# Later exponentials, later sums, and an earlier split of the first value weights in an eight-core attention, SSM and MoE kernel

**Profile.** How to read it: one execution, slowest core, us unless ns; L and a number is a source line. 1 busy time by engine, 2 the same in 40 slices (tenths; PEclk the granted TensorE clock), 3 DMA queues, 4 the chain that set the end, 5 groups by cost and what they waited for, 6 DMA issues and landing times.

```text
span 182.3 us, 3669 instructions; the slowest of 8 cores (179.2 to 182.3 us)
## 1 busy us (share of the span) xinstructions
PE 169.3 (93%) x1421; PEld 156.3 (86%) x1421; DVE 122.0 (67%) x226; ACT 111.1 (61%) x239; POOL 38.5 (21%) x48
## 2 busy tenths in 40 slices
PE   5979999929999999999999999999969999999991
PEld 5869899929999999999999999999969997996550
DVE  0459899674668677797767786778967725674541
ACT  2259878716865768657776758676574520595630
POOL 2152029733000600230050006003500011141100
PEclk9999999996999999999999999999999999999999
DMA  5995399843000030030004000200200791000000
GB/s 127 209 289 189 91 336 339 313 166 135 8 4 0 14 133 0 0 120 27 0 0 149 0 2 2 74 0 4 61 11 0 253 365 76 0 4 2 4 0 7
DMA packets 5524, 16.01 MB, mean 88 GB/s; under 512 B 772, under 2 KB 1796, under 8 KB 5124
## 3 DMA queue, kind: packets, MB, share of 16 engines
q1 hardware_dynamic: 5332, 15.46, 26.4%
q10 hardware_dynamic: 176, 0.33, 0.5%
HBM read 15.76 MB, written 0.03 MB: 87 GB/s over the span
## 4 chain that ended last, share of the span: by engine, by line
PE 67%; DMA 9%; SPq 7%; DVE 5%; POOL 5%; issue 3%; ACT 1%; DVEq 0%; ACTq 0%
PE sc_ps L463 15%; PE pv_ps L463 10%; DMA wout<-in_wout_t 7%; PE sc_ps L380 6%; PE sc_ps L382 5%; PE sc_ps L381 5%; SPq L278 4%; POOL wout L348 3%; PE misc_ps L407 3%; DMA wqk_sb<-in_wqk 3%; PE sc_ps L512 2%; PE sc_ps L720 2%; PE sc_ps L606 2%; PE tr_ps L443 1%; PE misc_ps L414 1%
## 5 line engine op out<-in xcount | busy, mean ns | idle before, releaser
L380 PE MATMUL sc_ps<-qk_hi,ctxT_hi 128*128 128x256 f32 x128 | 41.3, 323 | 0.8 <-DVE qk_lo L923 0.8
L382 PE MATMUL sc_ps<-qk_hi,ctxT_lo 128*128 128x256 f32 x128 | 36.3, 284 | 0.0
L381 PE MATMUL sc_ps<-qk_lo,ctxT_hi 128*128 128x256 f32 x128 | 36.1, 282 | 0.0
L380 PEld LDWEIGHTS sc_ps<-qk_hi,ctxT_hi 128*128 128x128 f32 x128 | 24.5, 191 | 2.0 <-DVE qk_lo L923 1.7
L326 POOL TENSOR_TENSOR wvo_hi<-wvo_sb,zero 128x640 fp32r<-128x640 f32 x7 | 10.1, 1449 | 76.0 <-PE tr_ps L382 71.9
L381 PEld LDWEIGHTS sc_ps<-qk_lo,ctxT_hi 128*128 128x128 f32 x128 | 24.4, 191 | 0.3
L382 PEld LDWEIGHTS sc_ps<-qk_hi,ctxT_lo 128*128 128x128 f32 x128 | 24.2, 189 | 0.0
L747 ACT ACTIVATE s_even<-sc_ps,pen 128x256 f32<-128x256 f32 x48 | 19.6, 479 | 4.7 <-PE sc_ps L382 4.4
L747 ACT ACTIVATE s_odd<-sc_ps,pen 128x256 f32<-128x256 f32 x48 | 19.8, 484 | 4.0 <-PE sc_ps L382 3.9
L935 DVE TENSOR_TENSOR upper<-upper,s_even 128x512 f32<-128x512 f32 x18 | 15.0, 832 | 5.3 <-ACT s_even L747 4.8
L935 DVE TENSOR_TENSOR upper<-upper,s_odd 128x512 f32<-128x512 f32 x18 | 14.4, 801 | 4.9 <-ACT s_odd L747 4.7
(11 more groups left out here) (240 smaller groups left out, 327.1 us busy)
## 6 DMA issues: line engine op xcount, KB each, us to landing
w_sb<-in_w SPq DMA_DIRECT2D x1, 3072.0 KB, 12.4
w_sb<-in_w SPq DMA_DIRECT2D x1, 2992.0 KB, 22.8
wvo_sb<-in_wvo SPq DMA_DIRECT2D x8, 320.0 KB, 2.9
wqk_sb<-in_wqk SPq DMA_DIRECT2D x7, 320.0 KB, 3.4
win<-in_win_t SPq DMA_DIRECT2D x1, 1288.0 KB, 15.2
ctxT_raw<-in_ctx_t SPq DMA_DIRECT2D x4, 256.0 KB, 8.6
wout<-in_wout_t SPq DMA_DIRECT2D x1, 512.0 KB, 12.0
wqk_sb<-in_wqk ACTq DMA_DIRECT2D x1, 320.0 KB, 4.4
```

The source lines that it names most:

```text
L380: nc.tensor.matmul(dst, w_hi, x_hi, start=begins, stop=False)
L381: nc.tensor.matmul(dst, w_hi, x_lo, start=False, stop=False)
L382: return nc.tensor.matmul(dst, w_lo, x_hi, start=False, stop=ends)
```

**Old kernel.**

| what | value |
|---|---|
| time, median of 3 runs | 185.95 us |
| the profiled execution's own time | 184.05 us |
| its span, slowest core (core 5) | 182.3 us |
| spans of cores 0, 1, 2, 3 | 179.4, 179.2, 181.8, 181.1 us |
| spans of cores 4, 5, 6, 7 | 179.6, 182.3, 180.2, 180.0 us |
| TensorE busy (PE) | 169.3 us, 93% |
| VectorE busy (DVE) | 122.0 us, 67% |
| ScalarE busy (ACT) | 111.1 us, 61% |
| GpSimd busy (POOL) | 38.5 us, 21% |
| chain that ended last, share of TensorE | 67% |

**Reference program.**

```python
x = x + xattn(layernorm(x), ctx, mask, Wq, Wk, Wv, Wo)
x = x + ssm(layernorm(x), ...)       # in_proj, conv, SSD scan, gated RMS norm, out_proj
x = x + moe(layernorm(x), ...)       # 16 experts, top 2, H = 176

def xattn(h, c, mask, Wq, Wk, Wv, Wo):   # h: 128 x 256, c: 2048 x 128, 16 heads, 8 kv heads, head size 128
    q, k, v = h @ Wq, c @ Wk, c @ Wv     # a pair of q heads shares one k and one v
    s = where(mask, q @ k.T / sqrt(128), -inf)
    return (softmax(s) @ v) @ Wo
```

**Change tried.** Each pair's four pieces of exponentials are taken at banks 4 and 6 of the next slot and banks 0 and 2 of the one after, where before all four stood in the next slot; the shifts move to banks 3, 5, 6 and, in the slot after, 1. The context sums start 2 chunks later (4 in place of 6 behind slot 1), so 28 chunks in place of 26 are left for the tail. On TensorE the projection of q moves from bank 3 to 4, the fold of k from 4 to 6, the projection of v from 1 to 2, the output projection from 3 to 4 and the turn of the context from 6 to 7. GpSimd does the first split of wvo ahead of its wait for wout and the four scalings. No operation is added or taken away.

```diff
--- before.py
+++ after.py
@@ -31,7 +31,6 @@
 NB = S // BANK
 NKV = 8
 PIECE = 4
-SHIFT_AT, EXP_AT = ((2, 3, 4, 6), (3, 4, 5, 6)), ((3, 4, 5, 7), (4, 5, 6, 7))
 CTX = P + 1
 WQK = KT * 2 * P + P
 WVO = P + 2 * D
@@ -338,6 +337,8 @@
                                pattern=[[1, G], [-1, G]], channel_multiplier=0).then_inc(const_ok, 1)
 
             for i in range(NKV):
+                if 1 <= i:
+                    split_wvo(i - 1)
                 if i == 1:
 
                     pool.wait_ge(vec_in, 48)
@@ -346,8 +347,6 @@
                     pool.wait_ge(wout_in, 16)
                     for j in range(NJ):
                         pool.tensor_scalar(wout[:, j], wout[:, j], normw[:, j:j + 1], 1.0, ALU.mult, ALU.mult).then_inc(wout_ok, 1)
-                if 1 <= i:
-                    split_wvo(i - 1)
             pool.wait_ge(ahead_exp, 1)
             pool.tensor_tensor(a_rate[:], a_rate[:], minus_one[:], ALU.mult).then_inc(ahead_exp, 1)
             pool.wait_ge(ahead_exp, 2)
@@ -430,8 +429,8 @@
             def turn_top(i):
 
                 pe.wait_ge(topped, i + 1)
-                if i >= 3:
-                    pe.wait_ge(outT_ok, i - 2)
+                if i >= 2:
+                    pe.wait_ge(outT_ok, i - 1)
                 for h in range(2):
                     last = nc.tensor.transpose(turned_ps[:, h * P:(h + 1) * P], top[:, h * P:(h + 1) * P], ident[:])
                 last.then_inc(top_ps, 1)
@@ -516,30 +515,34 @@
                 for b in range(2 * NB):
                     bank_scores(i, b)
                     if i >= 2:
-                        if b == 1 and i >= 3:
-                            project_v(i - 3)
-                        if b == 6:
+                        if b == 2:
+                            if i >= 3:
+                                project_v(i - 3)
+                            spread_top(i - 1)
+                        if b == 6 and i < LAST:
+                            fold_k(i + 1)
+                        if b == 7:
                             turn_context(i - 2)
-                        if b == 2:
-                            spread_top(i - 1)
                         context_sums(1)
                         if b == 1:
                             turn_top(i - 1)
                         context_sums(1)
-                    if i == 1:
-                        if b == 2:
+                        if b == 4:
+                            if i < LAST:
+                                project_q(i + 1)
+                            if i >= 3:
+                                project_out(i - 3)
+                    else:
+                        if b == 2 and i == 1:
                             turn_top(0)
-                        if b == 3:
+                        if b == 3 and i == 1:
                             spread_top(0)
-                    if i < LAST:
-                        if b == (1, 3)[i > 0]:
+                        if b == (1, 3)[i]:
                             project_q(i + 1)
-                        if b == (3, 4)[i > 0]:
+                        if b == (3, 4)[i]:
                             fold_k(i + 1)
-                    if b == 3 and i >= 3:
-                        project_out(i - 3)
                 if i == 1:
-                    context_sums(6)
+                    context_sums(4)
 
             pe.wait_ge(const_ok, 1)
             keep_clock(tr_ps[:, 1], WARM_START)
@@ -557,14 +560,13 @@
                 slot(i)
 
 
-            context_sums(3)
+            context_sums(4)
+            turn_top(LAST)
             project_v(LAST - 2)
-            context_sums(1)
-            turn_top(LAST)
             context_sums(2)
             spread_top(LAST)
             project_out(LAST - 2)
-            context_sums(4)
+            context_sums(6)
             fold_wvo()
             context_sums(4)
             turn_context(LAST - 1)
@@ -807,20 +809,27 @@
 
             for i in range(NKV):
                 for b in range(2 * NB):
-                    if b == (4, 6)[i > 0] and i < LAST:
-                        high_qk(i + 1)
-                    if b == 7 and i >= 2:
-                        high_outT(i - 2)
+                    if b == 0 and i >= 3:
+                        high_outT(i - 3)
+                    if b == 4 and i == 0:
+                        high_qk(1)
                     copy_scores(i, b)
-                    if b == 1 and i >= 3:
+                    if b == 2 and i >= 3:
                         high_v(i - 3)
                     if b == (3 if i == 1 else 2) and i >= 1:
                         take_below(i - 1)
-                    if b == (1, 3)[i > 0] and i < LAST:
+                    if b == (1, 3, 4)[min(i, 2)] and i < LAST:
                         take_q(i + 1)
-                    if i >= 1 and b in EXP_AT[i == 1]:
-                        exponentials(i - 1, PIECE * EXP_AT[i == 1].index(b), PIECE)
+                    if b == (5, 6)[i > 1] and 1 <= i < LAST:
+                        high_qk(i + 1)
+                    if i >= 1 and b in (4, 6):
+                        exponentials(i - 1, PIECE * (b // 2 - 2), PIECE)
+                    if i >= 2 and b in (0, 2):
+                        exponentials(i - 2, PIECE * (b // 2 + 2), PIECE)
+            high_outT(LAST - 2)
+            exponentials(LAST - 1, 2 * PIECE, PIECE)
             high_v(LAST - 2)
+            exponentials(LAST - 1, 3 * PIECE, PIECE)
             take_below(LAST)
             for k in range(4):
                 exponentials(LAST, 2 * k, 2)
@@ -994,24 +1003,29 @@
                     low_qk(0)
             for i in range(NKV + 1):
                 if i >= 1:
+                    raise_top(i - 1, 7)
+                    pair_top(i - 1)
                     if i >= 3:
                         low_outT(i - 3)
-                    raise_top(i - 1, 7)
-                    pair_top(i - 1)
                     pair_max(i - 1)
                 if i == NKV:
                     break
                 for b in range(1, 7):
-                    if b == (4, 6)[i > 0] and i < LAST:
+                    if b == 4 and i == 0:
+                        low_qk(1)
+                    raise_top(i, b)
+                    if b == 1 and i >= 2:
+                        shift_scores(i - 2, 3 * PIECE, PIECE)
+                    if b == 2 and i >= 3:
+                        low_v(i - 3)
+                    if b == 5 and i >= 2:
+                        take_context(i - 2)
+                    if b == (5, 6)[i > 1] and 1 <= i < LAST:
                         low_qk(i + 1)
-                    raise_top(i, b)
-                    if b == 1 and i >= 3:
-                        low_v(i - 3)
-                    if b == 4 and i >= 2:
-                        take_context(i - 2)
-                    if i >= 1 and b in SHIFT_AT[i == 1]:
-                        shift_scores(i - 1, PIECE * SHIFT_AT[i == 1].index(b), PIECE)
-
+                    if i >= 1 and b in (3, 5, 6):
+                        shift_scores(i - 1, PIECE * (3, 5, 6).index(b), PIECE)
+
+            shift_scores(LAST - 1, 3 * PIECE, PIECE)
             low_v(LAST - 2)
             for k in range(3):
                 shift_scores(LAST, 2 * k, 2)
```

**Outcome.** Change in run time: +0.67%.

The changed kernel takes 186.43 us (median of 20 runs) beside 185.53 us for the kernel before on the same chip: a ratio of 1.0067, interval 1.0040 to 1.0094. It is slower, by a little.

What follows compares the result with a forecast made beforehand. The prediction took TensorE to bound the middle slots (16.99 of 17.00 us busy). From 185.95 us it took off 2.3 us for the slowest core, counted 0 for slots and tail, and gave 183.7 us, range 181.4 to 186.2.

Steps and rivals of the forecast that it cites:

- TensorE is the bound in the middle slots, so moving exponentials, shifts and sums takes nothing off them: Middle slots: TensorE busy 16.99 of 17.00 us and every matmul kept, so the change was to gain nothing there.
- The early split takes the long wait for wqk, the projection weights, away: Early on core 5: wqk issued over 10 us sooner, so of TensorE's 3.3 us wait only 1 us stays.
- clock term: Core 5 after the wqk wait: granted clock of 0.89 over 14 us, costing an estimated 1.5 us more.
- The wait for the low part of the context behind slot 7 goes, waits of about that size come elsewhere, 0 in the sum: After slot 7: the 1.4 us outT_lo wait goes, similar waits come at the last maximum's turn and output projection; net 0.
- The slowest core moves only to the level of the others: Whole kernel: the best other cores span 179.2 us, so the slowest moves only to about 180, gaining 2.3 us.
- The other side: Slots and tail: VectorE or ScalarE late, 0.4 us in six slots, tail loses 2 us; 186.5 us, no own chance given.
- the 3.8 us that core 5 was to gain: Early on core 5: about 3.8 us expected from the shorter wqk wait and the clock after it.

**Why the prediction was wrong.**

**Main cause.** The new order of the work on TensorE, ScalarE and VectorE makes TensorE wait more, and nothing is gained against it. With GpSimd's old order put back into the changed kernel, the cores at a granted clock of 0.98 or more still take 182.7 us beside 180.0 of the kernel before; GpSimd's new order alone costs them nothing. Of the 3.4 us that a typical core loses,

- 1.2 us are lost in four middle slots, which grow from 16.88 to 17.17 us. Both orders have a collision there: GpSimd's split of the value weights stretches one maximum on VectorE from 0.68 to 1.96 us. With the change this happens one bank later and right ahead of a full queue that ends in the low part of the next pair's folded queries, for which TensorE then waits 0.7 us a slot. With the splits cut to 8 columns the slot is 16.1 us in the new order and 16.0 in the old. This part is shown by experiment.
- 0.8 us are lost ahead of them. TensorE waits 0.9 to 1.3 us for the first pair's exponentials, which are now taken later; on no core did it wait for exponentials before. This is read from rows; the stretch varies by up to 2 us from core to core.
- 1.3 us are lost between the last pair's folded queries and the end of the attention: two chunks of sums moved there (0.89 us) and longer waits (0.38 us), read from rows and not isolated.

So the collision is not the whole cause: with the splits of pairs 2 to 6 short in both kernels, those of the first two left whole, the new order is still 2.1 us a core slower (177.75 beside 175.65 us), and nearly all of that lies ahead of the middle slots and behind them.

**"TensorE is the bound in the middle slots, so moving exponentials, shifts and sums takes nothing off them": the step that failed.** The forecast took 16.99 of 17.00 us busy for a full engine, and put the change in the slots at 0. TensorE was not full: with the collision gone the same matmuls fit into 16.0 us. Its matmuls overlap and their ends are modelled, so the small gaps ahead of them count as busy; in one slot of the kernel before, the weight loads wait 0.19 us for the low part of the queries and 0.18 us for the maximum, while the matmuls show no idle time. The Trainium skill (Trainium Kernel Development and Optimization, § Performance Expectations) calls matmul busy time a bad metric since matmuls are pipelined, and names the busy share of weight loads instead. The traces agree: of 17 us the loads filled 16.38 before and 16.00 after, and 16.95 in the changed kernel with short splits (the stretch, us, then the busy time of PE, PEld, DVE, ACT and POOL, the clock, the DMA share and GB/s):

```profile
85.00:102.00 17.00, 17.00 (x149) 16.95 (x148) 12.14 (x20) 12.49 (x27) 0.40 (x2) 1.00 0.13 40
```

VectorE (13.03 us of 17 before) was far from full as well, so neither engine was a bound alone. My reading is that a loop of waits through both set the slot, and the place of the slow maximum in it set its length.

**"The early split takes the long wait for wqk, the projection weights, away": right as a mechanism, and empty as a gain.** The load was issued at 21.46 in place of 35.60 us and one core waited 1.3 us for it, where three had waited up to 3.3. But the early split runs beside the maxima of slot 0, four of which take 5.09 us in place of 3.08, and every core waits 2.2 to 2.6 us at TensorE's first transposition of the maximum, where none of before waited over 0.6. On its own this part of the change left a core at 179.3 us beside 179.8, and at 179.85 beside 180.0 in a second set. The sum had 2.3 us of gain for it; it missed the term that stands against it. Its clock term, an estimated 1.5 us after the wait on core 5, was nearer: the slot there took 18.0 us in place of 16.9.

**"The wait for the low part of the context behind slot 7 goes, waits of about that size come elsewhere, 0 in the sum": mis-sized.** The waits there were 1.80 us in place of 1.42, so nearly that, but the 0.89 us for two chunks of sums that the change moves to that place were left out. The stretch is 1.3 us longer.

**"The slowest core moves only to the level of the others": a half-truth that hid the size.** The others were thought to stay at about 180 us. They went to 182.9, while the slowest, without its 3.3 us for wqk, went only from 182.3 to 184.1 in the profiles. So a loss of 3.4 us on a typical core shows as 0.7% in the time of the slowest.

The other side was named as the less likely case: VectorE or ScalarE late for a bank in each slot, 0.4 us in six slots, and a tail longer by 2 us, which gave 186.5 us. It had the places right, VectorE late once a slot (0.3 us each) and the tail (1.3 us), but it took the later exponentials for the reason, and without the split they delay no slot from pair 4 on. That 186.5 lies so close to the measured 186.43 us is luck: 2.4 us for the slots and 2 for the tail were each too large, and they give 186.5 only against the 3.8 us that core 5 was to gain (185.95 - 3.8 + 4.4), a gain that no run showed.

**What to carry to other kernels.**

Before moving work between slots, look in the timeline for one operation that takes two or three times as long as its like, and for what GpSimd does meanwhile; then ask which wait stands behind that operation in the new order, since an order that only shifts the collision towards a late-needed result loses. Do not take a busy share near 100% on TensorE for proof that the other engines' order is free: look at the waits of its weight loads, and compare the start times of the same matmul in two slots. When an experiment removes a suspected cause, run it on both kernels, and see whether the difference between them goes and not only whether each gets faster. Where the time is that of the slowest of several cores, compare the spans of all, as a rare wait on one core hides what all the others lose.

**What the runs showed of the hardware.**

A maximum of two SBUF tiles, 128x512 in float32, takes 0.68 us on VectorE alone and 1.96 us when it begins just after a GpSimd operation of 1.55 us does; it then ends 0.55 us after GpSimd's does. It goes the other way too. In slot 7 of the kernel before, the split's first operation begins at 126.00, inside a shift that began at 125.77, and takes 2.10 us where it takes 1.25 elsewhere; the maximum behind it takes 1.18 us, and the next shift 2.04 where it takes 1.22 elsewhere. Not every VectorE operation is held up. Between those two, with the split's second operation running from 128.18 to 130.06, the one that scales the context has an input in PSUM and takes its usual 0.42 us:

```profile
128.77 0.42 DVE L966 TENSOR_TENSOR ctx_n<-sc_ps,rz 128x256 f32<-128x256 f32 x1
129.11 2.04 DVE L955 TENSOR_TENSOR s_even<-s_even,below 128x1024 f32<-128x1024 f32 x1
```

The same holds for qk_lo, 0.42 us inside a split as outside. With 8 columns a split operation takes 0.20 us, and no maximum of a middle slot takes over 0.69 us. Two operations of GpSimd, 2.8 us of 17 in a slot, thus set 0.9 to 1.1 us of TensorE's time, which was more than I had thought so small a share could.
